# Second expert product with the slots as output rows, in three tiles, and no transposition of its result

**Profiler page.** The page is one execution under the profiler, slowest core; times in us unless marked ns, Lnnn a source line. Parts: engine busy times, 40 slices in busy tenths (PEclk is TensorE's granted clock), DMA queues, the critical chain, the costliest instruction groups (busy, mean ns, idle before and its releaser), DMA issues.

```text
span 380.0 us, 6733 instructions
## 1 busy us (share of the span) xinstructions
PE 363.9 (96%) x2557; PEld 242.3 (64%) x2557; DVE 279.3 (74%) x369; ACT 250.4 (66%) x327; POOL 203.9 (54%) x283
## 2 busy tenths in 40 slices
PE   7999999999999999999998999999999999999993
PEld 7888778989989898889983333434443434334332
DVE  3996672548657484847457999999999999999414
ACT  1656653574838374746537777787888978787880
POOL 2104764079422525242407527986788959868440
PEclk9999999999999999999999999999999999999999
DMA  7696969996944758524108106062451618020011
GB/s 234 176 353 249 317 217 318 358 304 206 284 165 145 218 159 226 159 100 146 36 2 208 49 14 167 3 168 61 97 129 43 141 44 202 24 60 3 3 56 55
DMA packets 35564, 56.03 MB, mean 147 GB/s; under 512 B 3966, under 2 KB 22412, under 8 KB 35532
## 3 DMA queue, kind: packets, MB, share of 16 engines
q1 hardware_dynamic: 26960, 34.22, 27.5%
q0 software_dynamic: 7344, 20.20, 19.6%
q10 hardware_dynamic: 1228, 1.19, 0.9%
HBM read 37.37 MB, written 17.83 MB: 145 GB/s over the span
## 4 chain that ended last, share of the span: by engine, by line
PE 60%; POOL 10%; DVE 9%; issue 9%; DMA 8%; ACT 2%; ACTq 0%; SPq 0%; POOLq 0%; DVEq 0%
PE ps L1365 15%; PE ps L1347 10%; PE ps L1241 10%; PE ps L1095 8%; PE ps L1097 7%; PE ps L1096 7%; DMA slots_scratch<-zeros 4%; POOL slots_scratch L466 4%; DVE negm L969 4%; DVE wi_l L921 2%; PE ps L1090 2%; DMA b_rows<-in_L_attn_Wqkv_b 2%; POOL wo_l L456 2%; DMA acc<-in_L_attn_hidden_states 1%; DVE hidden L995 1%
## 5 line engine op out<-in xcount | busy, mean ns | idle before, releaser
L969 DVE TENSOR_REDUCE negm<-ps 128x2 f32<-128x1024 f32 x128 | 150.8, 1213 | 23.6 <-PE ps L1241 22.1
L792 ACT ACTIVATE probs<-ps 128x1024 f32<-128x1024 f32 x128 | 127.7, 1024 | 30.5 <-PE ps L1347 29.0
L456 POOL TENSOR_TENSOR wo_l<-raw_wo,wo_h 128x1024 fp32r<-128x1024 f32 x16 | 38.4, 2407 | 76.3 <-ACT wo_h L682 76.3
L1365 PE MATMUL ps<-probs,vslot 128*32 128x512 f32 (+1 forms) x640 | 71.4, 519 | 0.2
L1241 PE MATMUL ps<-stack 48*128 48x512 f32 x256 | 59.0, 457 | 2.8 <-DVE negm L969 2.3
L995 DVE TENSOR_TENSOR hidden<-g,hidden 128x640 fp32r<-128x640 f32 x32 | 32.2, 1005 | 38.1 <-ACT hidden L748 38.1
L1347 PE MATMUL ps<-stack 50*128 50x512 f32 x256 | 59.4, 465 | 0.4 <-ACT probs L792 0.2
L1347 PEld LDWEIGHTS ps<-stack 50*128 50x128 f32 x256 | 23.7, 183 | 44.2 <-DVE negm L969 20.7
L494 POOL DMA_DIRECT2D stack<-parts_scratch x96 | 49.1, 522 | 1.3 <-PE ps L1097 1.3
L1241 PEld LDWEIGHTS ps<-stack 48*128 48x128 f32 x256 | 24.0, 184 | 30.5 <-ACT probs L792 17.2
L1095 PE MATMUL ps<-hidden,wo_h 128*128 128x320 f32 x128 | 41.6, 325 | 0.6 <-POOL wo_l L456 0.6
(11 more groups left out here) (157 smaller groups left out, 621.6 us busy)
## 6 DMA issues: line engine op xcount, KB each, us to landing
stack<-parts_scratch POOLq DMA_DIRECT2D x96, 128.0 KB, 3.5
raw_wi<-in_L_ffn_wi SPq DMA_DIRECT2D x16, 512.0 KB, 5.7
raw_wo<-in_L_ffn_wo SPq DMA_DIRECT2D x16, 512.0 KB, 4.8
parts_scratch<-parts SPq DMA_DIRECT2D x16, 512.0 KB, 5.0
slots_scratch<-zeros POOLq DMA_DIRECT2D x1, 2560.0 KB, 15.7
acc<-in_L_attn_hidden_states SPq DMA_DIRECT2D x4, 512.0 KB, 5.6
expert_rows_scratch<-y_rows SPq DMA_DIRECT2D x8, 256.0 KB, 2.1
out<-acc SPq DMA_DIRECT2D x3, 512.0 KB, 3.3
```

The source lines that it names most:

```text
L456: pool.tensor_tensor(piece(k, wi_l, wo_l), piece(k, raw_wi, raw_wo), piece(k, wi_h, wo_h).bitcast(F32), ALU.subtract).then_inc(w_lo[k], 1)
L792: act.activation(probs[:, st, HP * pr:HP * pr + HP, :], ps[:, 2 * slot:2 * slot + 2, :], ACT.Exp, scale=SCALE).then_inc(s_exp, 1)
L969: dve.tensor_reduce(negm[:, g % 2, c:HG * TB:8], ps[:, slot:slot + 2, :], AX_X, ALU.max, negate=True).then_inc(s_red, 1)
L1365: last = pe.matmul(ps[32 * j:32 * j + 32, 6, col], vslot[:, u, st, j, :], probs[:, st, HP * pr + side, col], start=(st == 0), stop=(st == ...
```

**Timings so far.**

| | before |
|---|---|
| median of 3 runs | 382.69 us |
| profiled execution, its own time | 381.75 us |
| its span in the trace | 380.0 us |
| PE busy | 363.9 us (96%), 2557 matmuls |
| PE weight loads busy | 242.3 us (64%) |
| DVE busy | 279.3 us (74%) |
| ACT busy | 250.4 us (66%) |
| POOL busy | 203.9 us (54%) |
| PE's share of the chain that ended last | 60% |
| granted TensorE clock, mean | 0.999 |

**Computes.**

```python
xn = layernorm(x)                                  # x: (4, 512, 256), float32
x = x + attention(xn) + mixture(xn)                # attention: 16 heads of 16
# mixture: 2048 tokens, 8 experts, each with C = 320 slots; a token goes to the expert of its largest gate
h = einsum('ech,ehi->eci', dispatch_data, wi)      # 320 x 256 by 256 x 1024
h = gelu(h)
expert_out = einsum('eci,eih->ech', h, wo)         # 320 x 1024 by 1024 x 256
ans = einsum('tec,ech->th', combine_weights, expert_out)
```

**Modification.** The second product takes the inner rows as weights and the expert's output weights as the moving operand, so the output has the slots on the partitions: three tiles of 128, 128 and 64 slots by 256 features. The first two tiles run together through the eight inner tiles; the third runs through all eight behind them, into the free half of bank 2. The transposition back and the copy to yT are gone; VectorE copies the rows from PSUM banks 2 and 3, at the head of its work for the next expert. s_yhalf is now signalled in the third tile's pass.

```diff
             def rows_back(e):
-                dve.wait_ge(s_yb, e + 1)
+                dve.wait_ge(s_y, e + 1)
                 if after(e, 0):
                     dve.wait_ge(d_y, 32 * e)
-                bank = back_bank(e)
-                dve.tensor_copy(y_rows[:, 0:2, :], ps[:, bank, :].rearrange("p (t d) -> p t d", d=D)).then_inc(s_yr, 1)
-                dve.tensor_copy(y_rows[0:CAP - 2 * P, 2, :], ps[0:CAP - 2 * P, bank + 1, 0:D]).then_inc(s_yr, 1)
+                dve.tensor_copy(y_rows[:, 0:2, :], ps[:, 2:4, 0:D]).then_inc(s_yr, 1)
+                dve.tensor_copy(y_rows[0:CAP - 2 * P, 2, :], ps[0:CAP - 2 * P, 2, D:2 * D]).then_inc(s_yr, 1)
...
             def expert(e):                                   # VectorE
+                if after(e, 0):
+                    rows_back(e - 1)
                 for j in range(HALF):
...
-                    if j == 0 and after(e, 0):
-                        rows_back(e - 1)
...
-                act.wait_ge(s_y, e + 1)                      # ScalarE, expert(e)
-                if after(e, 0):
-                    act.wait_ge(s_yb, e)
-                act.activation(yT[:], ps[:, 2:4, 0:CAP], ACT.Copy).then_inc(s_yT, 1)
...
-            def turn_back(e):                                # TensorE
...
-                for r, (at, rows) in enumerate(ROW_TILES):
-                    for kt in range(KT):
-                        to = r % 2 * D + kt * P
-                        last = turn(ps[0:rows, back_bank(e) + r // 2, to:to + P], yT[:, kt, at:at + rows], ident[:])
-                last.then_inc(s_yb, 1)
+            def result(e, i, r, bank, col):
+
+                at, rows = ROW_TILES[r]
+                if i % HALF == 0:
+                    pe.wait_ge(w_lo[2 + i // HALF], e + 1)
+                if i % 2 == 0:
+                    pe.wait_ge(s_gl, HALF * e + i // 2 + 1)
+                return product(ps[0:rows, bank, col:col + D], (hidden[:, i, HIGH, at:at + rows], hidden[:, i, LOW, at:at + rows]),
+                               (wo_h[:, i, :], wo_l[:, i, :]), i == 0, i == FT - 1)
...
                 if after(e, 0):
-                    pe.wait_ge(s_yT, e)
+                    pe.wait_ge(s_yr, 2 * e)
                 for i in range(FT):
-                    if i % HALF == 0:
-                        pe.wait_ge(w_lo[2 + i // HALF], e + 1)
-                    if i % 2 == 0:
-                        pe.wait_ge(s_gl, HALF * e + i // 2 + 1)
-                    for m in range(KT):
-                        col = slice(m * P, (m + 1) * P)
-                        last = product(ps[:, 2 + m, 0:CAP], (wo_h[:, i, col], wo_l[:, i, col]),
-                                       (hidden[:, i, HIGH, :], hidden[:, i, LOW, :]), i == 0, i == FT - 1)
+                    for r in range(2):
+                        result(e, i, r, 2 + r, 0)
+                    if i in max_at:
+                        first_max(FIRST_OF[e] + max_at.index(i), e)
+                for i in range(FT):
+                    last = result(e, i, 2, 2, D)
                     if i == HALF - 1:
                         last.then_inc(s_yhalf, 1)
-                    if i == FT - 1:
-                        last.then_inc(s_y, 1)
-                    if i in max_at:
-                        first_max(FIRST_OF[e] + max_at.index(i), e)
+                last.then_inc(s_y, 1)
```

More of the change, by code:

```diff
@@ L247, in transformer_block @@
         s_h, s_gelu, s_gh, s_gl = sem("s_h"), sem("s_gelu"), sem("s_gh"), sem("s_gl")
-        s_y, s_yT, s_yb, s_yr, d_y = sem("s_y"), sem("s_yT"), sem("s_yb"), sem("s_yr"), sem("d_y")
+        s_y, s_yr, d_y = sem("s_y"), sem("s_yr"), sem("d_y")
         d_gather = [sem(f"d_gather{b}") for b in range(B)]
@@ L306, in row_bank @@
             return ROW_BANKS[1] if after(e, 0) else ROW_BANKS[0]
-        def back_bank(e):
-            return SPARE_BANK if e < E - 1 else 6
         def max_bank(g):
@@ L1008, in _ @@
                 expert(e)
+            rows_back(E - 1)
             weights_of_tokens()
@@ L1044, in _ @@
                     reduce_max(g + 2, c)
-                    if g == 0 and c == 0:
-                        rows_back(E - 1)
                     if g > 0 and c == 1:
@@ L1209, in turn_rows @@
                     pe.wait_ge(s_lo, N_QK)
-                if e > 1:
-                    pe.wait_ge(s_yr, 2 * e - 2)
+                if e > 0 and FIRST_OF[e - 1]:
+                    pe.wait_ge(s_red, FIRST_OF[e - 1])
                 for kt in range(KT):
@@ L1255, in first_max @@
                 row_maxima(*divmod(n, 8), 2)
-            def turn_back(e):
[L1258 to L1262, removed]
-                for r, (at, rows) in enumerate(ROW_TILES):
-                    for kt in range(KT):
-                        to = r % 2 * D + kt * P
-                        last = turn(ps[0:rows, back_bank(e) + r // 2, to:to + P], yT[:, kt, at:at + rows], ident[:])
-                last.then_inc(s_yb, 1)
+            def result(e, i, r, bank, col):
[6 more added lines that the diff above has]
+                               (wo_h[:, i, :], wo_l[:, i, :]), i == 0, i == FT - 1)
             def expert(e):
@@ L1289, in expert @@
                         last.then_inc(s_h, 1)
-                    if i == 2 and after(e, 0):
-                        turn_back(e - 1)
                 if before(e, E - 1):
@@ L1294, in expert @@
                 else:
-                    pe.wait_ge(s_yr, 2 * E - 2)
+                    pe.wait_ge(s_red, FIRST_OF[E - 1])
                     turn_max(0)
                 if after(e, 0):
-                    pe.wait_ge(s_yT, e)
+                    pe.wait_ge(s_yr, 2 * e)
                 for i in range(FT):
-                    if i % HALF == 0:
-                        pe.wait_ge(w_lo[2 + i // HALF], e + 1)
-                    if i % 2 == 0:
-                        pe.wait_ge(s_gl, HALF * e + i // 2 + 1)
-                    for m in range(KT):
-                        col = slice(m * P, (m + 1) * P)
-                        last = product(ps[:, 2 + m, 0:CAP], (wo_h[:, i, col], wo_l[:, i, col]),
-                                       (hidden[:, i, HIGH, :], hidden[:, i, LOW, :]), i == 0, i == FT - 1)
+                    for r in range(2):
[4 more added lines that the diff above has]
+                    last = result(e, i, 2, 2, D)
                     if i == HALF - 1:
                         last.then_inc(s_yhalf, 1)
-                    if i == FT - 1:
-                        last.then_inc(s_y, 1)
-                    if i in max_at:
-                        first_max(FIRST_OF[e] + max_at.index(i), e)
+                last.then_inc(s_y, 1)
             for e in range(E):
@@ L1326, in free_slot @@
                 if at == 1:
-                    pe.wait_ge(s_yT, E)
+                    pe.wait_ge(s_yr, 2 * E)
                 if at < 3:
@@ L1389, in _ @@
                     weigh(g - 1, TB - 1, 0)
-                else:
-                    turn_back(E - 1)
                 scores(g, 1)
```

**Forecast.** TensorE was taken to bound the kernel through the experts; 382.7 us plus 6 us for the second product and 3.5 us for longer row-maxima waits gave about 392 us, with 387.5 to 396 us to hold 8 times in 10.

**After the run.** Change in run time: +4.9%.

The changed kernel takes 400.75 us (median of four executions, 398.96 to 403.95) against 382.62 us: a ratio of 1.0489, 95% interval 1.0453 to 1.0524. It is slower by 18 us, where 9 us were forecast (392 us), and outside the range. The profiled execution took 398.96 us, its span is 397.1 us.

A forecast was written before the change was run, and what follows sets the result against it.

The forecast's parts named there:

- the forecast had 6 us: Second product over eight experts: net 0.75 us more TensorE time per expert, 6 us in all.
- the product grows from 7.0 to 8.5 us per expert: Second product on TensorE: 48 matmuls of 320 columns, 7.04 us, become 72 of 256 columns, 8.5 us.
- the forecast had 0.118: Second product: matmuls of 256 columns start 0.118 us apart, estimated by the slope between two measured sizes.
- The rival, that the small tile would go at half the distance: 64-slot tile's 24 matmuls 0.06 us apart, saving 1.4 us per expert; about 381 us; chances: faster 0.04, within 0.5% 0.05.
- The net price of 0.75 us per expert: Each expert on TensorE: 1.4 us more for the second product, less the dropped transposition back and its slower start.
- the forecast 1.4 us: Second product of each expert: 8.5 us on TensorE after the change, 1.4 us more than before.
- dropping the transposition: Each expert on TensorE: the transposition back goes, 0.57 us and about 0.1 us of a slower start behind it.
- The wait for the second row-maxima matmul: Experts 2 to 5: TensorE arrives 0.9 us sooner, so its 0.24 us wait for VectorE grows, 3.5 us in all.
- the later s_yhalf: Within the experts: splitting of the output weights is delayed by about 2 us, which has slack, so no cost.
- Nothing was counted for the start of attention: Start of attention: a copy and a transposition leave the way, VectorE's row copies enter it; counted as nothing.

**Why it is slower, and why the prediction was right in direction and too small.**

The change made the kernel slower by 18 us, in two about equal parts. One, 8.5 us, stays when the matmuls are put in another order: it is mostly TensorE's own work, 72 matmuls per expert for 48. The other, 9 to 10 us, is the place of the third tile of slots behind the other two, which releases the output weights late and packs the row-maxima matmuls of attention more tightly. With the third tile beside the others, in a bank of its own, and the maxima spaced accordingly, the kernel took 391.09 us, against 382.63 us for the kernel before and 400.75 us as changed.

In the profiled executions the eight experts took 154.6 us for 138.6 us. Of these 16.0 us, 3.7 us are new waits for the next expert's low rows (xdT_l), 3.6 us are longer waits for row maxima, and 8.7 us are left for the product itself, where the forecast had 6 us.

- That TensorE bounds the stretch, and that the product grows from 7.0 to 8.5 us per expert, was right. The matmuls of 256 columns start 0.120 us apart, and those of the 64-slot tile 0.114 us; the forecast had 0.118. The rival, that the small tile would go at half the distance, did not happen: half the weight columns, the same moving columns, nearly the same price.
- The net price of 0.75 us per expert came out in experts 2 to 5, but by luck. With GpSimd's loads set ahead of its split and the row-maxima matmuls further apart, those waits are gone, and these experts take 18.9 us for 18.0 to 18.1 before. The second product grew by the forecast 1.4 us (10.4 us for 9.0 us, its wait left out). But dropping the transposition gave back 0.45 us and not 0.67 us: the stretch ahead of that product takes 8.46 us for 8.90 us, since TensorE now pauses 0.26 us within the first product, by the timeline until ScalarE's GELU has read the bank that comes next (a step of 0.41 us for 0.15 us, from 138.92 us; the GELU ended at 139.18 us). And the time before holds the wait of 0.24 us, which the new one does not. Experts 6 and 7, which had no such wait, pay 1.05 and 1.1 us. The first expert pays the full 1.4 us, since it never had a transposition to lose, and the second one 1.3 us, 0.7 us of it a longer wait for the output weights (wo_l). All eight cost 8.0 us more there, and the forecast of 6 us was too small.
- The wait for the second row-maxima matmul was forecast to grow by 3.5 us in all. It grew by 3.6 us (four waits of 1.06 to 1.19 us, 4.6 us in all, for 1.0 us). The mechanism also stands: with these matmuls further apart that wait was gone from experts 3, 4 and 5, and the kernel took 393.16 us.
- The step that failed is the sentence that the later s_yhalf, the signal that the first half of the output weights is past, delays the splitting of these weights "by about 2 us, which has slack". Against the next expert's start it was 3.6 us. The weights themselves had slack: TensorE waited for them 0.68 us after and 0.63 us before. But GpSimd works through a list in order. The late split of the first half pushed its stack loads, and these the split of the second half, into the moment when VectorE forms the second low part of the hidden rows. That instruction took 3.04 us, for 1.59 us before and 0.82 us when nothing holds it. ScalarE's GELU buffers, the next expert's low rows and the row maxima wait in a row behind it. Price in TensorE's waits: 3.7 us for the low rows. Shown from two sides: with the loads set ahead of the split, 394.94 us and no wait for the low rows; with only the signal made late in the kernel before, 386.63 us against 382.63 us. The rival, that the row copies at the head of VectorE's list make it late, is out: with them back in their old place the kernel took 399.35 us, with the same waits for the low rows.
- VectorE is held whole, not slowed: its instruction ended 0.70 us after GpSimd's split did (142.71 + 2.39 = 145.10 us, and 145.80 us). The Trainium skill, "SBUF — State Buffer", section "Who interferes with whom", states that a VectorE instruction with two SBUF inputs contends with a GpSimd instruction that reads SBUF, for a port pair that is an exclusive lock, while one with at most one SBUF input does not, outside the modes in which VectorE uses both of its port pairs. The trace agrees: in the changed kernel a row copy out of PSUM took its usual 0.69 us (from 137.47 us) wholly within another split (137.30 to 139.69 us).
- Nothing was counted for the start of attention, and its waits indeed cost nothing in sum. From the first scores to the end the profiled execution is 1.3 us longer than before (182.2 us for 180.9), with waits of 0.67 us for VectorE's row copies and 1.10 us for the first reduction. But with the row copies within the experts back in their old place, the changed kernel had the same two waits and took 180.8 us there. What differs is the granted clock in the first 10 us of attention, 0.83 in the one and 1.00 in the other. The clock has a part in the median too: the four executions of the changed kernel took 398.96, 399.21, 402.3 and 403.95 us at mean granted clocks of 0.992, 0.989, 0.981 and 0.977, while the profiled execution of the kernel before, 381.75 us, had 0.999. At 0.999, an execution with GpSimd's loads ahead and the maxima further apart took 388.97 us, 7.2 us more.

**What to carry to other kernels.**

Turning a product round trades a transposition for a fresh count of matmuls: count ceil(rows / 128) tiles at the price of full ones, since a part-filled tile of weights streams all the moving columns (here 2.7 us for 64 slots and 2.9 us for 128). When a pass is moved behind others, look at what its operands release and follow that release through every instruction list that it feeds, to the engine that is held meanwhile, and not only to the next use of the buffer. Where a work list holds both an operation that waits and independent loads behind it, try the loads ahead of the one that waits: here that alone gave back 5.8 us.

**What the runs showed of the hardware beyond expectation.**

A VectorE instruction can be held before GpSimd's computing instruction starts by the record. With the late signal alone in the kernel before, the second hidden part started at 99.80 us and took 4.34 us, while GpSimd issued two loads out of SBUF (ones, from 99.88 us) and began its split only at 101.06 us. In the changed kernel the same instruction took 4.16 us from 100.62 us, with the split from 101.70 us. Another such instruction, at 98.49 us in the changed kernel, ran in its usual 0.83 us while GpSimd issued loads out of DRAM (97.50 to 100.54 us). Loads out of SBUF are not enough for it either: in the kernel before, one that started at 96.58 us, with the same two loads issued from 95.89 to 97.05 us and no split until 97.51 us, took 0.83 us. Spans on GpSimd are rough; whether the split came earlier than recorded stays open.

At the start of attention the granted clock fell in the changed kernel, by the windows of 2 us (busy time of PE, PEld, DVE, ACT and POOL, then PEclk, DMA share and GB/s):

```profile
218.00:220.00 2.00, 1.76 (x9) 0.80 (x9) 1.41 (x3) 1.22 (x3) 2.00 (x5) 1.00 1.00 345
220.00:222.00 2.00, 2.00 (x10) 0.23 (x10) 1.14 (x1) 1.77 (x2) 2.00 (x5) 0.59 0.99 238
222.00:224.00 2.00, 2.00 (x14) 0.99 (x14) 1.02 (x1) 0.59 (x1) 0.51 (x1) 0.55 0.91 202
224.00:226.00 2.00, 1.89 (x14) 0.49 (x6) 1.85 (x3) 1.17 (x2) 0.00 (x0) 1.00 0.11 22
```

A mean of 0.55 is a stretch mostly at 1.2 GHz. TensorE had been busy for 1.45, 1.02 and 1.76 us of the three windows of 2 us before it. Eight of the value products then took 1.92 us, and 1.07 us a group later:

```profile
220.29 1.92 PE L1347 MATMUL ps<-probs,vslot 128*32 128x512 f32 x8
...
227.19 1.07 PE L1347 MATMUL ps<-probs,vslot 128*32 128x512 f32 x8
```

The kernel before ran its start of attention at full clock. The two longer waits there do not bring the fall by themselves: with the row copies within the experts back in their old place, the changed kernel had both, kept the full clock there, and the same eight value products took 1.06 us. In that execution the clock fell in expert 2 instead, to 0.68 and 0.50 in the windows from 108 to 112 us, behind TensorE's wait of 2.00 us there. The changed kernel had that wait too and kept its clock through it. What decides where the clock falls stays open.
